# Moving half of the closing products, the mask and the rope tables to GpSimd, and rearranging the work around them

## Chip, cores and metric

The kernel runs on one core of one Trainium2 chip. The metric is the device time of one execution in microseconds, lower being better. All data is float32 unless it says bf16.

## What is computed

Eight sublayers, one after the other, each adding to a residual stream X of 2048 tokens by 128 channels: attention with 16 heads and product-key experts (L0), attention and experts (L1), phasor memories and a two-layer windowed transformer (L2), a state-space mixer and experts (L3). The change touches L0 attention, both parts of L2 and the L3 mixer. The memories of L2, cut to what matters:

```python
k, v = x @ Wk, x @ Wv                      # x: normed stream, 16 heads x 64 = 1024 channels
# per channel, two phasors: one of the position, one of the key
pos_angle = t * freqs
key_angle = 10.0 * k
mem  = cumsum(v * binder, axis=time)       # for cos and sin of both angles
out  = real(mem * probe) / sqrt(t + 1)     # closing product with cos and sin
y    = gate-weighted sum of both, @ Wo
```

The transformer, twice: shift half of the channels by one token, project to q, k, v; normalize q and k, scale them (`q_scale`, `k_scale`), turn them by rotary tables; attend within a window of 64 and the one before, under a mask; project; then a gated feed-forward layer. The mixer ends in `y * rsqrt(mean(y * y) + eps) * norm_w`, over 256 channels.

## The kernel before

Tokens lie in 16 tiles of 128 (`NT`) or 4 blocks of 512 (`NB`). Each sublayer is a run of blocks of code. In one, each engine (TensorE, ScalarE, VectorE, GpSimd, and SyncE for transfers) has its own program, executed in order, and semaphores carry the dependences: `wait_ge` holds an engine's queue. Between blocks stands a barrier of all engines, and each `sublayer` scope adds one more.

**The memories (`l2_memories`, L1975 on).** 32 steps n: 8 chunks of 128 channels, for each 4 blocks of 512 tokens. TensorE projects to k and v. ScalarE makes the angles and the number of turns (`angles`, L2033 to L2045). VectorE subtracts the turns in two instructions and clamps to plus and minus pi (`reduce`: L2101, L2103, L2105, which raises `red3`). ScalarE takes the absolute value and the sines (`trig`: L2053, L2054, L2057, which raises `trig_done`). GpSimd multiplies v with cos and sin (L2085 for positions, L2086 for keys). VectorE sums over time (`scans`: four of L2113, whose first input is a constant 1 in PSUM) and multiplies the running sums with cos and sin again (`finals`, L2119, 128x2048, all four at once: the closing products). TensorE multiplies with the gated output weights (L2023). The order on VectorE is written out by hand:

```python
for n in range(N + 1):
    if n >= 1:
        finals(n - 1)
    if n + 2 < N:
        reduce(n + 2)
    if n < N:
        scans(n)
```

GpSimd's step n waits for `v_copied`, for `red3` to reach n + 2 (L2076), for `y_ready` of block n - 4 and for `trig_done` of n. At the end VectorE adds the result to X (L2094).

**The transformer.** `layernorm` loads the rope tables and scales beside it. `transpose_shifted` (a block of its own, run at the head of `l2_qkv`) transposes the stream with TensorE (L2190) into four banks, copies them out by VectorE and ScalarE (L2198, L2208), and multiplies the cos table by the scales on VectorE and the sin table on GpSimd (L2179). Then comes the block of the qkv projection (L2295). `l2_window_attention` first builds the mask on GpSimd (L2388 to L2399) and clears parts of `prob`; VectorE waits for the mask, copies a piece of it (L2493) and adds it to the scores of TensorE (L2414) in L2494.

**L0 attention.** 8 pairs of heads, 40 items (`NI`) each, in slots. Units of work that prepare the next pair (49 of them, `PREP`) are spread over the slots of the present one. The last, `row`, stands at slot 37: TensorE transposes there (L465) what VectorE split from the maxima (L686 to L696). Output units (`out`) stand 9 slots behind a block's last item.

**L3 mixer.** ScalarE squares the gated result of the scan (L3018, both halves of 128 channels); in `l3_out` TensorE sums them over channels (L3136), then projects (L3143).

Of the kernel before, what the change touches and what calls it, by code (L numbers as in the profile page):

```python
# [187 lines left out]
def l0_attention(nc, X, K, W):  # L188
# [41 lines left out]
    for p in range(PAIRS):  # L230
# [1697 lines left out]
def l2_attention(nc, X, K, W):  # L1928
# [3 lines left out]
    with sublayer(nc) as sp:  # L1932
        xn = sp.sb("xn", [P, NT, D])
        xT = sp.sb("xT", [P, T])
        pos = sp.sb("positions", [P, T])
        posi = sp.sb("positions_int", [P, NB, BANK], I32)
# [20 lines left out]
        def number(pool):  # L1957
# [4 lines left out]
            for b in range(NB):  # L1962
                nc.gpsimd.iota(posi[:, b, :], pattern=[[1, BANK]], base=b * BANK, channel_multiplier=0).then_inc(numbered, 1)
            for b in range(NB):
                pool.wait_ge(numbered, b + 1)
                nc.gpsimd.tensor_copy(pos[:, b * BANK:(b + 1) * BANK], posi[:, b, :])

        layernorm(nc, K, X, xn, xT, on_sync=load, on_pool=number)
        l2_memories(nc, X, K, xT, pos, consts, gate, freq, rs, wo, wk, wv, cs, loaded, w_loaded)
# [3 lines left out]
def l2_memories(nc, sp, X, K, xT, pos, consts, gate, freq, rs, wo, wk, wv, cs, loaded, w_loaded):  # L1973
# [9 lines left out]
    wog = sp.sb("wo_gated", [P, 2, C, D])  # L1983
    ang = sp.sb("angles", [P, 2, T])
    turns = sp.sb("turns", [P, 2, T])
    v = sp.sb("v", [P, T])
# [6 lines left out]
    names = ("one_set gated k_ready v_ready v_copied ang_pos ang_key rounded turned red1 red2 red3 abs_done trig_done prods mems finals y_ready").split()  # L1993
# [6 lines left out]
    with nc.Block() as block:  # L2000
        @block.tensor
        def _(pe):
            pe.wait_ge(w_loaded, 48)
            for s in range(N + LAG):
# [8 lines left out]
                if s >= LAG:  # L2013
# [4 lines left out]
                    pe.wait_ge(S["finals"], n + 1)  # L2018

                    for j in range(TPB):  # L2020
                        t = b * TPB + j
                        for i in range(4):
                            last = nc.tensor.matmul(psY[:, b, j * D:(j + 1) * D], prod[:, i, t * P:(t + 1) * P],  # L2023
                                                    wog[:, i // 2, u, :],
# [4 lines left out]
        def _(act):  # L2029
# [41 lines left out]
        def _(pool):  # L2071
            for n in range(N):
                b = n % NB
                pool.wait_ge(S["v_copied"], n + 1)
                if n:
                    pool.wait_ge(S["red3"], min(n + 2, N))  # L2076
# [3 lines left out]
                if n == 1:  # L2080
                    pool.wait_ge(loaded, 48)
                    for i in range(2):
                        nc.gpsimd.tensor_tensor(wog[:, i, :, :], wo[:, :, :], bcast(gate[:, i, :].unsqueeze(2), [P, C, D]), ALU.mult).then_inc(S["gated"], 1)
                two_v = bcast(v[:, blocks[b]].unsqueeze(1), [P, 2, BANK])
                nc.gpsimd.tensor_tensor(prod[:, 0:2, blocks[b]], two_v, cs[:, 0:2, shifted(b)], ALU.mult).then_inc(S["prods"], 1)  # L2085
                nc.gpsimd.tensor_tensor(prod[:, 2:4, blocks[b]], two_v, cs[:, 2:4, blocks[b]], ALU.mult).then_inc(S["prods"], 1)  # L2086

        @block.vector
        def _(dve):
# [17 lines left out]
            def scans(n):  # L2107
                b = n % NB
                for i in range(4):
# [58 lines left out]
@scoped  # L2168
def transpose_shifted(nc, sp, K, src, dst, tab, scl, tables_loaded, on_sync):

    HF = D // 2
    turned = sp.ps("turned", [P, NB, BANK])
    turned_ready = sp.sem("turned_ready")
    with nc.Block() as block:
        block.sync(on_sync)

        def scale_table(eng, i):
            table = tab[:, i, :, :, :]
            eng.tensor_tensor(table, table, bcast(scl[:, i, :, :].unsqueeze(1), [P, NT, 2, 64]), ALU.mult)  # L2179

        @block.gpsimd
        def _(pool):
            pool.wait_ge(tables_loaded, 16 * 8)
            scale_table(nc.gpsimd, 1)

        @block.tensor
        def _(pe):
            for b in range(NB):
# [1167 lines left out]
```

## Time and profile before

| | |
|---|---|
| time, median of 3 runs | 3774.2 us (3764.08 to 3778.49) |
| profiled execution, own time | 3769.54 us |
| its span | 3767.7 us |
| TensorE busy | 3169.8 us (84%) |
| VectorE busy | 2403.6 us (64%) |
| ScalarE busy | 1737.7 us (46%) |
| GpSimd busy | 1817.3 us (48%) |
| mean granted TensorE clock | 0.93 of full speed |
| memories, first scans to last addition | 2360.04 to 2683.69 us |

The shares are means over stages with different limits: a stage has to be read by itself, from the instruction that the engine with no gaps is at. The span is the profiler's; the execution's own time lies 1.8 us above it. PE is TensorE, ACT ScalarE, DVE VectorE, POOL GpSimd.

### The profile page before, as it was taken

What the parts mean: (1) busy time and instruction counts of PE and PEld (TensorE: products, weight loads), DVE (VectorE), ACT (ScalarE), POOL (GpSimd) and SP (SyncE); (2) the same over time, 40 slices, a digit from 0 to 9 for tenths busy, and PEclk for the clock granted to TensorE, in tenths of its full rate; (3) what the DMA queues carried; (4) which work ended last, traced back from release to release, by engine and by line L of the source; (5) the groups of instructions that cost most, each with busy time, mean ns of one, the idle gap of its engine ahead of it and who ended that gap; (6) DMA issues with size and microseconds to landing.
All of it is one profiled execution on the core that took longest, in us unless ns stands there. A gap on an engine that the chain in (4) does not pass through costs nothing. (4 is left out here: it accounts for less than half of the span.)

```text
span 3767.7 us, 52262 instructions
## 1 busy us (share of the span) xinstructions
PE 3169.8 (84%) x19642; PEld 1732.9 (46%) x19673; DVE 2403.6 (64%) x3843; ACT 1737.7 (46%) x2866; POOL 1817.3 (48%) x1272
## 2 busy tenths in 40 slices
PE   5999999999977798849988997667578778897898
PEld 3333333333323498822224333555347456445666
DVE  6877777777635698863114444999776676687112
ACT  2223333333335576648882223766366466223332
POOL 4567677767782587732212443434463353254000
PEclk9999999999998899979998999788889989898899
DMA  1000000000000000000001000000000100000100
GB/s 43 1 1 1 1 1 1 1 1 1 1 1 26 1 1 1 1 6 1 1 2 54 1 0 17 1 1 1 35 1 6 37 1 8 30 6 1 46 0 11
DMA packets 23513, 33.29 MB, mean 9 GB/s; under 512 B 9530, under 2 KB 19492, under 8 KB 22308
## 3 DMA queue, kind: packets, MB, share of 16 engines
q1 hardware_dynamic: 23268, 30.02, 2.4%
q8 instruction: 154, 2.52, 0.3%
q14 instruction: 91, 0.75, 0.1%
HBM read 28.24 MB, written 1.05 MB: 8 GB/s over the span
## 5 line engine op out<-in xcount | busy, mean ns | idle before, releaser
L576 POOL TENSOR_TENSOR prob_sum<-prob_sum,prob 128x1024 f32<-128x1024 f32 (+3 forms) x264 | 526.3, 1993 | 131.4 <-ACT prob L503 108.9
L503 ACT ACTIVATE prob<-ring 128x1024 f32<-128x1024 f32 (+1 forms) x320 | 286.6, 896 | 639.7 <-PE ring L400 619.2
L669 DVE TENSOR_REDUCE bank_max<-ring 128x2 f32<-128x1024 f32 (+2 forms) x320 | 335.0, 1058 | 83.2 <-PE ring L461 76.9
L397 PE MATMUL ring<-q,k 64*128 64x512 f32 (+3 forms) x1280 | 317.4, 573 | 11.9 <-issue 5.1
L416 PE MATMUL outs<-prob,v 128*64 128x512 f32 (+3 forms) x1280 | 310.3, 564 | 11.6 <-POOL prob L606 11.6
L1444 ACT ACTIVATE prob<-scores 128x1024 f32<-128x1024 f32 (+3 forms) x320 | 266.1, 894 | 42.6 <-PE scores L1385 42.4
L1024 POOL TENSOR_TENSOR all_sums<-sim_tile 128x1024 f32<-128x1024 f32 x128 | 247.8, 1966 | 60.7 <-DVE picked L1108 36.3
L1142 PE MATMUL weights<-diag_rz,picked 128*128 128x128 f32 x2048 | 243.2, 280 | 38.6 <-ACT diag_rz L1052 23.3
L1142 PEld LDWEIGHTS weights<-diag_rz,picked 128*128 128x128 f32 x2048 | 237.3, 195 | 43.4 <-ACT diag_rz L1052 23.8
L2023 PE MATMUL y<-wo_gated,prods 128*128 128x128 f32 x1024 | 167.3, 340 | 106.1 <-DVE prods L2119 106.1
L2023 PEld LDWEIGHTS y<-wo_gated,prods 128*128 128x128 f32 x1024 | 161.2, 252 | 130.8 <-DVE prods L2119 123.7
L1835 POOL TENSOR_TENSOR hidden<-hidden,weight_rows 128x512 f32<-128x512 f32 x108 | 135.4, 1268 | 175.2 <-DVE hidden L1863 89.3
L1458 POOL TENSOR_TENSOR prob<-prob,causal_k 128x256 f32<-128x256 f32 x128 | 90.0, 728 | 221.1 <-ACT prob L1444 221.0
L397 PEld LDWEIGHTS ring<-q,k 64*128 64x128 f32 x1280 | 101.7, 187 | 179.7 <-issue 111.5
L1046 ACT ACTIVATE all_exps<-all_sums,neg_best 128x512 f32<-128x512 f32 x256 | 170.5, 681 | 28.1 <-DVE picked L1108 22.7
L1108 DVE SCALAR_TENSOR_TENSOR picked<-all_sums,best,all_exps 128x512 f32<-128x512 f32 x256 | 176.5, 735 | 3.2 <-PE weights L1142 2.1
L1859 DVE TENSOR_TENSOR silu<-sigmoid,gate 128x512 f32<-128x512 f32 (+1 forms) x108 | 74.1, 686 | 153.6 <-ACT sigmoid L1798 153.5
L1647 DVE SCALAR_TENSOR_TENSOR X<-y,expert_weights,X 128x128 f32<-128x128 f32 x128 | 36.1, 344 | 207.1 <-PE y L1614 207.0
L1798 ACT ACTIVATE sigmoid<-gate 128x512 f32<-128x512 f32 (+1 forms) x108 | 64.3, 595 | 221.7 <-PE up L1739 221.7
L2404 POOL TENSOR_TENSOR prob<-prob,rden 128x1536 f32<-128x1536 f32 x32 | 88.0, 2750 | 145.9 <-DVE rden L2531 145.9
L1637 ACT ACTIVATE hidden<-gate,b 128x512 f32<-128x512 f32 x128 | 87.8, 687 | 151.6 <-PE gate L1604 151.5
L2085 POOL TENSOR_TENSOR prods<-v,cos_sin 128x1024 f32<-128x1024 f32 x32 | 64.0, 2001 | 189.6 <-DVE angles L2105 170.3
(500 smaller groups left out, 7286.0 us busy)
## 6 DMA issues: line engine op xcount, KB each, us to landing
rope_tables<-const_xpos SPq DMA_DIRECT2D x2, 2048.0 KB, 7.2
w_all<-in_L_ffn_W SPq DMA_DIRECT2D x2, 2048.0 KB, 10.7
taps_of_channel<-in_l_taps SPq DMA_DIRECT2D x1, 2048.0 KB, 7.1
w_all<-in_L_ffn_Wd SPq DMA_DIRECT2D x1, 1728.0 KB, 15.9
w_all<-in_L_ffn_Wg SPq DMA_DIRECT2D x1, 1584.0 KB, 7.0
w_all<-in_L_ffn_Wu SPq DMA_DIRECT2D x1, 1584.0 KB, 10.9
wqkv<-in_L_ffn_wqkv SPq DMA_DIRECT2D x2, 768.0 KB, 9.4
X<-in_L_attn_resid_pre SPq DMA_DIRECT2D x1, 1024.0 KB, 4.8
```

Of the source, the lines that this page charges most:

```text
L397: nc.tensor.matmul(ps[:, h * BANK:h * BANK + w], k32[r, p % 2, k * P:(k + 1) * P], q32[r, p % 2, cols], start=True, stop=False)
L416: last = nc.tensor.matmul(psZ[r, BANK - w:BANK], V[:, p % 2, k, r], prob[:, n % PROBS, h * BANK:h * BANK + w], start=(k == 0), stop=(k == ...
L503: nc.scalar.activation(prob[:, n % PROBS, :].rearrange(two, h=2)[:, :, 0:w], ring(("qk", n)).rearrange(two, h=2)[:, :, 0:w], ACT.Exp).then ...
L576: nc.gpsimd.tensor_tensor(total[:, :, BANK - w:BANK], before[:, :, BANK - w:BANK], prob[:, n % PROBS, :].rearrange(two, h=2)[:, :, 0:w], A ...
L669: nc.vector.tensor_reduce(bmax[:, :, t, j], both[:, :, 0:w], axis=AX_X, op=ALU.max).then_inc(S["dve_used"], 1)
L1024: nc.gpsimd.tensor_tensor(sums[:, n % RING, :].rearrange("p (i j) -> p i j", j=NK), bcast(simt[:, u % 2, h, :].unsqueeze(2), [P, NK, NK]), ...
L1046: nc.scalar.activation(psE[:, m % RING, :], sums[:, n % RING, i * BANK:(i + 1) * BANK], ACT.Exp, bias=nmax[:, u % 2, h:h + 1]).then_inc(S[ ...
L1108: nc.vector.scalar_tensor_tensor(out=picked[:, n % RING, half], in0=sums[:, n % RING, half], scalar=best[:, u % 2, h, TOP - 1:TOP], in1=ps ...
L1142: last = nc.tensor.matmul(psW[:, u % 2, e // TPB, (e % TPB) * P:(e % TPB + 1) * P], picked[:, n % RING, e * P:(e + 1) * P], diag[:, n % RI ...
L1444: nc.scalar.activation(prob[:, n % RING, :].rearrange(two, j=2)[:, :, 0:w], psS[:, n % 3, :].rearrange(two, j=2)[:, :, 0:w], ACT.Exp, scal ...
L1835: nc.gpsimd.tensor_tensor(h, h, cwr[:, g % 2, :], ALU.mult).then_inc(S["weighed"], 1)
L2023: last = nc.tensor.matmul(psY[:, b, j * D:(j + 1) * D], prod[:, i, t * P:(t + 1) * P], wog[:, i // 2, u, :], start=(u == 0 and j == 0 and ...
```

## The change

1. Memories. GpSimd takes the closing products of the positions (`prod[:, 0:2]`), two blocks behind; VectorE keeps those of the keys (`prod[:, 2:4]`). TensorE, ScalarE and VectorE's scans wait for both. GpSimd's wait for `red3` is gone. The gated weights lie partly in `wo`'s place, `v` in `xn`'s, and the integer positions in one block's buffer, which is refilled. Behind its last products GpSimd builds the window mask, once for both layers, and scales both rope tables.
2. Transformer. Tables are loaded during the memories (first layer) and during the feed-forward layernorm (second), and scaled by GpSimd: at the end of the memories, and beside the first layer's feed-forward. `transpose_shifted` is gone: its transposes and copies stand at the head of the qkv block, through two banks. `prob` is cleared once, beside the first layernorm. A new scope, `l2_both`, holds memories and transformer.
3. L0 attention. Preparing units are spread over two slots less (pairs 2 to 7), output units stand 11 instead of 9 slots behind.
4. L3. ScalarE squares into a small buffer, GpSimd adds the two halves, four chunks behind, and TensorE's sum over channels needs half of the matmuls.

```diff
-                s = (p - 1) * NI + i * (NI - 4) // PREP
+                s = (p - 1) * NI + i * (NI - 6) // PREP
...
-            behind_pv[p * NI + last_of[b] + 9].append(("out", p, b))
+            behind_pv[p * NI + last_of[b] + 11].append(("out", p, b))
...
+    def build_mask(self, nc, pool):
+        nc.gpsimd.memset(mask[:, :, :], 0.0).then_inc(self.masked, 1)
...
+    def scale(self, nc, pool, l):
+        pool.wait_ge(self.loaded[l], 16 * 8)
+        for i in range(2):
+            table = self.tab[:, i, :, :, :]
+            nc.gpsimd.tensor_tensor(table, table, bcast(self.scl[:, i, :, :].unsqueeze(1), [P, NT, 2, 64]), ALU.mult)
...
                     pe.wait_ge(S["finals"], n + 1)
+                    pe.wait_ge(S["finals_pos"], n + 1)
...
                     act.wait_ge(S["finals"], n - NB + 1)
+                    act.wait_ge(S["finals_pos"], n - NB + 1)
...
+            def finals(n):
+                pool.wait_ge(S["mems"], 4 * n + 2)
+                b = n % NB
+                nc.gpsimd.tensor_tensor(prod[:, 0:2, blocks[b]], mem[:, 0:2, blocks[b]], cs[:, 0:2, shifted(b)], ALU.mult).then_inc(S["finals_pos"], 1)
             for n in range(N):
                 b = n % NB
                 pool.wait_ge(S["v_copied"], n + 1)
-                if n:
-                    pool.wait_ge(S["red3"], min(n + 2, N))
                 if n >= NB:
                     pool.wait_ge(S["y_ready"], n - NB + 1)
                 pool.wait_ge(S["trig_done"], 2 * (n + 1))
...
+                if n >= 2:
+                    finals(n - 2)
                 two_v = bcast(v[:, blocks[b]].unsqueeze(1), [P, 2, BANK])
...
+            finals(N - 2)
+            finals(N - 1)
+            tables.build_mask(nc, pool)
+            tables.scale(nc, pool, 0)
...
             def finals(n):
                 b = n % NB
                 dve.wait_ge(S["mems"], 4 * (n + 1))
-                nc.vector.tensor_tensor(prod[:, :, blocks[b]], mem[:, :, blocks[b]], cs[:, :, shifted(b)], ALU.mult).then_inc(S["finals"], 1)
+                nc.vector.tensor_tensor(prod[:, 2:4, blocks[b]], mem[:, 2:4, blocks[b]], cs[:, 2:4, shifted(b)], ALU.mult).then_inc(S["finals"], 1)
...
-            dve.wait_ge(S["mask_ready"], 1)
...
+            def squares_summed(q):
+                pool.wait_ge(S["squared"], q + 1)
+                nc.gpsimd.tensor_tensor(squares[:, chunk(q)], sq[:, q % 2, 0, :], sq[:, q % 2, 1, :], ALU.add).then_inc(S["sq_summed"], 1)
```

## Rows read from the trace of the kernel before

**Rows 1.** Busy time by windows: window, its length, busy time of each engine (instructions), granted clock, DMA.
```profile
30.00:1000.00 970.00, 928.94 (x5522) 363.75 (x5552) 735.65 (x836) 305.25 (x353) 659.79 (x439) 0.98 0.00 1
...
2360.00:2676.00 316.00, 211.96 (x1102) 174.39 (x1102) 312.94 (x247) 201.66 (x235) 136.04 (x64) 0.82 0.00 1
```

**Rows 2.** Groups by line in the memories: busy us, mean ns; idle before, releaser.
```profile
L2085 POOL TENSOR_TENSOR prods<-v,cos_sin 128x1024 f32<-128x1024 f32 x32 | 64.0, 2001 | 189.6 <-DVE angles L2105 170.3 <-ACT cos_sin L2057 19.3
```

**Rows 3.** Timeline of VectorE, one steady step: start us, length us, instruction.
```profile
2484.49 4.56 DVE L2113 TENSOR_TENSOR_SCAN mems<-ones,prods 128x512 f32<-128x512 f32 x4
2489.08 2.29 DVE L2119 TENSOR_TENSOR prods<-mems,cos_sin 128x2048 f32<-128x2048 f32 x1
2491.29 1.22 DVE L2101 SCALAR_TENSOR_TENSOR angles<-turns,angles 128x1024 f32<-128x1024 f32 x1
2492.54 1.23 DVE L2103 SCALAR_TENSOR_TENSOR angles<-turns,angles 128x1024 f32<-128x1024 f32 x1
2493.80 0.69 DVE L2105 TENSOR_SCALAR angles<-angles 128x1024 f32<-128x1024 f32 x1
2494.41 4.80 DVE L2113 TENSOR_TENSOR_SCAN mems<-ones,mems,prods 128x512 f32<-128x512 f32 x4
```

**Rows 4.** Timeline of ScalarE and GpSimd in the same step.
```profile
2484.68 1.06 ACT L2053 ACTIVATE turns<-angles 128x1024 f32<-128x1024 f32 x1 [3.05 <-DVE angles L2105]
2484.70 2.00 POOL L2085 TENSOR_TENSOR prods<-v,cos_sin 128x1024 f32<-128x1024 f32 x1 [6.02 <-DVE angles L2105]
...
2486.59 1.14 ACT L2057 ACTIVATE cos_sin<-turns,round_and_half_pi 128x1024 f32<-128x1024 f32 x1
2486.66 2.19 POOL L2086 TENSOR_TENSOR prods<-v,cos_sin 128x1024 f32<-128x1024 f32 x1
```

**Rows 5.** Timeline of VectorE and GpSimd in the first step.
```profile
2360.04 4.56 DVE L2113 TENSOR_TENSOR_SCAN mems<-ones,prods 128x512 f32<-128x512 f32 x4
...
2363.97 2.00 POOL L2085 TENSOR_TENSOR prods<-v,cos_sin 128x1024 f32<-128x1024 f32 x1
...
2364.64 3.48 DVE L2119 TENSOR_TENSOR prods<-mems,cos_sin 128x2048 f32<-128x2048 f32 x1
...
2365.93 4.23 POOL L2086 TENSOR_TENSOR prods<-v,cos_sin 128x1024 f32<-128x1024 f32 x1
...
2368.04 3.20 DVE L2101 SCALAR_TENSOR_TENSOR angles<-turns,angles 128x1024 f32<-128x1024 f32 x1
...
2373.15 4.80 DVE L2113 TENSOR_TENSOR_SCAN mems<-ones,mems,prods 128x512 f32<-128x512 f32 x4
```

**Rows 6.** Timeline of VectorE at the end of the memories.
```profile
2656.09 4.80 DVE L2113 TENSOR_TENSOR_SCAN mems<-ones,mems,prods 128x512 f32<-128x512 f32 x4
...
2671.51 4.80 DVE L2113 TENSOR_TENSOR_SCAN mems<-ones,mems,prods 128x512 f32<-128x512 f32 x4
...
2682.57 1.12 DVE L2094 SCALAR_TENSOR_TENSOR X<-y,rsqrt_t,X 128x128 f32<-128x128 f32 x4 [0.83 <-PE y L2023]
```

**Rows 7.** Timeline at the start of layers 0 and 1.
```profile
2697.02 0.58 ACT L2208 COPY hT<-turned 64x512 f32<-64x512 f32 x1
...
2707.13 1.19 PE L2295 MATMUL qkv<-wqkv,hT 128*128 128x512 f32 x1 [9.37 <-PEq L57]
...
2970.05 4.52 POOL L2179 TENSOR_TENSOR rope_tables<-rope_tables,qk_scales 128x2048 f32<-128x2048 f32 x1 [39.84 <-POOLq L57]
...
2977.42 1.19 PE L2295 MATMUL qkv<-wqkv,hT 128*128 128x512 f32 x1 [5.42 <-PEq L57]
```

**Rows 8.** Timeline at the start of the window attention of layer 0.
```profile
2785.11 2.08 PE L2414 MATMUL scores<-kT,qT 64*128 64x128 f32 x16 [1.92 <-PEq L57]
...
2788.65 0.43 DVE L2493 COPY masked_scores<-mask 128x512 f32<-128x512 f32 x1 [10.74 <-POOL mask L2399]
```

**Rows 9.** Waits of TensorE in L0 attention: us in total, times, longest.
```profile
PE ring L465 <- DVE neg_max_parts L696: 17.3, 7, 3.7
```

**Rows 10.** Timeline of TensorE at the start of L3's output block.
```profile
3440.57 3.55 PE L3136 MATMUL sum_of_squares<-ones,mixed_squares 128*128 128x2 f32 x16 [5.49 <-PEq L57]
```

More of the change, by code:

```diff
@@ L1930, in l2_attention, with l2_both @@
+def l2_both(nc, X, K, W):
+    with sublayer(nc) as sp:
+        tables = RopeTables(sp, W)
+        l2_attention(nc, X, K, W, tables)
+        l2_transformer(nc, X, K, W, tables)
+def l2_attention(nc, X, K, W, tables):
     C = 8
@@ L1962, in number, with l2_memories @@
             for b in range(NB):
[L1963 to L1966, printed above, removed]
+                if b:
+                    pool.wait_ge(numbered, 2 * b)
+                nc.gpsimd.iota(posi[:, :], pattern=[[1, BANK]], base=b * BANK, channel_multiplier=0).then_inc(numbered, 1)
+                pool.wait_ge(numbered, 2 * b + 1)
+                nc.gpsimd.tensor_copy(pos[:, b * BANK:(b + 1) * BANK], posi[:, :]).then_inc(numbered, 1)
         layernorm(nc, K, X, xn, xT, on_sync=load, on_pool=number)
-        l2_memories(nc, X, K, xT, pos, consts, gate, freq, rs, wo, wk, wv, cs, loaded, w_loaded)
+        l2_memories(nc, X, K, xT, v, pos, consts, gate, freq, rs, wo, wk, wv, cs, loaded, w_loaded, tables)
 @scoped
-def l2_memories(nc, sp, X, K, xT, pos, consts, gate, freq, rs, wo, wk, wv, cs, loaded, w_loaded):
+def l2_memories(nc, sp, X, K, xT, v, pos, consts, gate, freq, rs, wo, wk, wv, cs, loaded, w_loaded, tables):
     C = 8
@@ L1992, in l2_memories @@
     psOne = sp.ps("ones", [P, BANK])
-    names = ("one_set gated k_ready v_ready v_copied ang_pos ang_key rounded turned red1 red2 red3 abs_done trig_done prods mems finals y_ready").split()
+    names = ("one_set gated k_ready v_ready v_copied ang_pos ang_key rounded turned red1 red2 red3 abs_done trig_done prods mems finals finals_pos y_ready").split()
     S = {n: sp.sem(n) for n in names}
@@ L2000, in l2_memories @@
     with nc.Block() as block:
+        block.sync(tables.load(0))
         @block.tensor
@@ L2283, in l2_qkv, with shifted_copy @@
     with nc.Block() as block:
+        block.sync(load_wo)
+        def shifted_copy(copy, b):
+            lo = b * BANK
+            copy(hT[0:HF, lo:lo + BANK], psT[0:HF, b % 2, :])
+            return copy(hT[HF:D, lo + 1:lo + BANK + 1], psT[HF:D, b % 2, :])
         @block.tensor
         def _(pe):
-            pe.wait_ge(tables_loaded, 16 * 8)
-            for t in range(NT + 2):
+            for b in range(NB):
+                if b >= 2:
+                    pe.wait_ge(S["h_by_dve" if b % 2 == 0 else "h_by_act"], 1)
+                for j in range(TPB):
+                    last = nc.tensor.transpose(psT[:, b % 2, j * P:(j + 1) * P], Y[:, b * TPB + j, :], K.ident[:, :])
+                last.then_inc(S["h_turned"], 1)
+            for t in range(NT + 2):
+                if t < NT and t % TPB == 0:
+                    pe.wait_ge(S["h_by_dve"], t // TPB // 2 + 1)
+                    if t >= TPB:
+                        pe.wait_ge(S["h_by_act"], (t // TPB + 1) // 2)
+                if t == 2:
+                    pe.wait_ge(S["h_by_dve"], 2)
+                    pe.wait_ge(S["h_by_act"], 2)
                 if t < NT:
@@ L2310, in _ @@
         def _(act):
+            for b in (1, 3):
+                act.wait_ge(S["h_turned"], b + 1)
+                shifted_copy(nc.scalar.copy, b).then_inc(S["h_by_act"], 1)
             for t in range(NT + 2):
@@ L2572, in l2_geglu, with _ @@
     with nc.Block() as block:
+        if next_tables:
+            @block.gpsimd
+            def _(pool):
+                next_tables.scale(nc, pool, l + 1)
         @block.tensor
@@ L2961, in _ @@
                     gated(q - 2)
+                if q >= 4:
+                    squares_summed(q - 4)
             gated(NT - 2)
             gated(NT - 1)
+            for q in range(NT - 4, NT):
+                squares_summed(q)
         @block.tensor
@@ L3134, in _ @@
                     t = b * TPB + j
-                    for c in range(2):
-                        last = nc.tensor.matmul(psM[:, b % 2, 2 * j:2 * j + 2], squares[:, c, t * P:(t + 1) * P], K.ones[:, 0:2], start=(c == 0), stop=(c == 1))
+                    last = nc.tensor.matmul(psM[:, b % 2, 2 * j:2 * j + 2], squares[:, t * P:(t + 1) * P], K.ones[:, 0:2], start=True, stop=True)
                 last.then_inc(S["ms_ready"], 1)
```

155 lines of the change are left out of this document (67 added, 88 removed).

## Prediction

> **What bounds the kernel now.** I read the table of stages by windows first [rows 1]. L0 attention is TensorE's (929 of 970 us busy). The memories stage (`l2_memories`, 2360 to 2676 us) is VectorE's: 313 of its 316 us are busy, while GpSimd has 136. The diff's largest edit is there, so I went on to the groups by line [rows 2] and then to the instructions of one block in order of time [rows 3, 4].
>
> A block n of 512 tokens costs VectorE, from the start S of one block's scans to the next: four scans, the closing products (L2119, 2.29 us on 128x2048), two reductions (L2101, L2103), the clamp (L2105). From 2484.49 to 2494.41 that is 9.92 us [rows 3]. Over the 28 steady steps, from 2373.15 [rows 5] to 2656.09 [rows 6], it is 282.9 / 28 = 10.10 us each. No gap is left, so the step is VectorE's queue.
>
> GpSimd's two products stand exactly in the shadow of the scans: they start 0.2 us after S and end at S + 4.4, and the engine then idles, 170 us in all behind L2105 [rows 2, 4]. What the reader is to see is why that matters [rows 5]. In the first step GpSimd was late and ran outside the scans. L2085 ran 2363.97 to 2365.97; VectorE's closing products, issued at 2364.64, took 3.48 instead of 2.29 us, so they waited 1.3. L2086, issued at 2365.93, took 4.23 instead of 2.19 [rows 4]: it waited for VectorE. L2101, issued at 2368.04, took 3.20 instead of 1.22: it waited until GpSimd ended at 2370.16 and then needed 1.08. The engines alternate whole instructions; they don't share. The scans, whose first input is a constant in PSUM, keep 4.56 to 4.80 us with GpSimd beside them [rows 3, 4]. So that step took 13.11 us (2360.04 to 2373.15).
>
> The Trainium skill, SBUF — State Buffer, Who interferes with whom, has this as a rule: a VectorE instruction with two SBUF inputs and a GpSimd instruction that reads SBUF exclude each other for the whole instruction, and the one that issues first wins. Its Perfetto Trace Analysis page, Optimizing Scalar/DVE Operations, warns that moving work between these two might therefore not help. By that rule the moved half is paid for again wherever it meets VectorE outside the scans, and the trace agrees (the 4.23 and 3.20 us).
>
> **The change, part by part.**
>
> *Memories, steady steps.* Half of the closing products moves to GpSimd: VectorE saves half of 2.29, about 1.1 us a block, and GpSimd gains a third product of the size of L2085 (2.0). The diff also removes GpSimd's wait on `red3` (L2076), which was what held its products back to the scans. What holds them now is `trig_done`. ScalarE starts block n+2's three functions 0.2 us after S_n and ends them at S_n + 3.24 (2486.59 + 1.14 - 2484.49) [rows 4]; with 0.15 us of signal GpSimd starts at S + 3.4. Its queue is then: closing products of n, products of n+2. I walk one step with durations of rows 3 and 5:
> - S + 3.4 to 5.4: GpSimd, closing products (2.0).
> - The scans end at S + 4.8; VectorE's half of the closing products waits until 5.4, ends 6.5 (1.1).
> - GpSimd's first product waits, 6.5 to 8.5. L2101 waits until 8.5, ends 9.6 (1.08).
> - GpSimd's second product, 9.6 to 11.7 (2.1). L2103 waits until 11.7, ends 12.8.
> - The clamp (0.61 to the next start) gives S' = S + 13.45.
>
> GpSimd is empty from 11.7 until the next 3.4, so nothing pushes it back into the shadow: the pattern repeats. ScalarE and TensorE, busy 202 and 212 of 316 us now [rows 1], under 7 us a block, fit in 13.45. The price is 13.45 - 10.10 = 3.35 us, times 28 = +94 us. The first step was already contended: 0. The last three steps have no reduction left: VectorE's products 1 to 2 us shorter, -2. Bounds of a step: never disturbed, 4.7 + 1.1 + 1.25 + 1.26 + 0.61 = 8.95 (-1.15); most that alternation could cost, three GpSimd products all between VectorE's instructions, 8.95 + 6.1 = 15.05 (+4.95). I take 13.45, since only the start at S + 3.4 fits the wait in the code.
>
> The same skill's Perfetto Trace Analysis page, GPSIMD Engine Instruction, advises timing GpSimd by start-to-start spacing, not by the listed span. Here that is 1.96 for L2085 against 2.00 listed; by it the sum would fall by some 3 us, which changes nothing.
>
> *End of the memories.* GpSimd gets the mask and both table scalings behind its last product. From the last scans' start T = 2671.51 the stage now ends at T + 12.2 (2682.57 + 1.12) [rows 6]. New: GpSimd's closing products end T + 4.4, the mask 2.5 (now at most 3.5, 2785.1 to 2788.65, with the clearing of `prob`, which moves elsewhere) [rows 8], two scalings of 4.5 [rows 7]: T + 16.2. So +4. SyncE's eight transfers for the tables have 300 us of cover here; the shared transfer queue is empty. The one posi buffer makes iota and cast alternate: 0 to +0.5 under the layernorm, taken as 0. An extra scope is one more barrier: +1 (blocks stand about 1.2 us apart).
>
> *Transformer, start of a layer.* The block of its own for transposing, with the scalings, goes. Layer 0: first qkv matmul at 2707.13; ScalarE ends bank 1's copies at 2697.6 (2697.02 + 0.58), one more bank of transposes is 0.9, so 2698.5: -8.5. Layer 1: 2977.42, its block starts at 2970.05; transposes and copies of some 3 us give -4.5 (bounds -3 to -5) [rows 7]. The scalings of layer 1 move under the gated feed-forward, where GpSimd is idle for 40 us; at most one 0.4 us meeting with VectorE: 0. The mask, twice: VectorE starts at 2788.65 behind it, while the scores are there at 2787.2 (2785.11 + 2.08), and the copy that stands first hides behind their matmuls. The sum L2494 could then start at 2787.2 instead of 2789.0 (2788.65 plus most of 0.43): -1.75 each, -3.5 [rows 8].
>
> *L0 attention.* The preparing units end two slots earlier, so the split of the maxima is ready sooner. TensorE waits for it 17.3 us in 7 waits [rows 9]; six, of 2.3, lie at the starts of pairs 2 to 7 (pair 1's spacing is unchanged): at most -13.7. Two slots are over 4.6 us of TensorE, more than 2.3. I take -10, since denser units load VectorE (736 of 970 us) and GpSimd; bounds -14 to +4. The later `out` units cost nothing.
>
> *L3.* GpSimd adds the halves of the squares, TensorE drops half of L3136: only the first group (3.55 us) [rows 10] stands on the path, -1.8. The additions at the scan's end +1.3. Sixteen additions of about 0.35 us can block VectorE, 0 to +5, taken +2. Sum +1.5.
>
> Sum: +94 - 2 + 4 + 1 - 8.5 - 4.5 - 3.5 - 10 + 1.5 = +72. On the profiled execution's own 3769.5 us (span 3767.7 and 1.8 around it) that is 3842; it stands 4.7 below the median of the three runs, 3774.2, whose own spread (3764 to 3778) is larger. I predict 3842.
>
> **The rivals.**
> 1. *No collision* (the change does what it promises on VectorE): steps of 8.95, -1.15 x 28 = -32; all terms but the steps' +94 sum to -22; 3769.5 - 32 - 22 = 3715. For it: of 32 blocks all but the first two and one at the end show no collision now. Against it: they are those that `red3` keeps in the scans, and GpSimd's 6.1 us no longer fit in 4.7 in any case. It decides only if a product beside L2101 costs it under 0.3 us (a quarter of that row's length), where it costs 2.0 [rows 5]. Chance 0.08.
> 2. *GpSimd stays in the shadow, only what overflows it collides*: 8.95 + (6.1 - 4.7) = 10.35 a step, +0.25 x 28 = +7; 3769.5 + 7 - 22 = 3754, just about no change. For it: if GpSimd had a lasting backlog it would run through the scans. Against it: with a backlog, alternation lets it do five instructions in a step where it needs three, so the backlog drains. Chance 0.12.
> 3. *GpSimd later than S + 4.8* (ScalarE's functions slip): all three products collide, 15.05 a step, +139 - 22 = 3886. Against it: ScalarE idles 3.0 us before each [rows 4]. Chance 0.06.
>
> Forecast 0.74.
>
> **How the numbers follow.** The forecast's own range is 3822 to 3862 (L0 and L3 bounds, a tenth of the steps' +94). Outside it I reach down to 3788, which is a step that collides half as often (+47 instead of +94, L0 at its best: 3769.5 + 47 - 22 - 4 = 3790), and up to 3876, most of the way to rival 3. Rivals 1 and 2, together 0.2, stay out. A change under 0.5% (19 us) can't be told from none here: slower 0.80 (forecast and rival 3), same 0.11 (rival 2, nearly all), faster 0.09 (rival 1 and the edge of 2).
>
> **What would show it.** Right: L2101 and L2103 near 3.1 us in the mean, the clamp near 0.69, GpSimd's first product near 3.1, scans unchanged, steps of 13.4, some 414 us from the first scans to the last addition to X, where there are 323.7. L465's wait down to about 4 us. First qkv matmul 4.2 us after the transposes begin. Wrong: L2101 still at 1.22 (rival 1), or VectorE's idle time rising instead of its instructions' lengths, which would mean a semaphore and not the port.

## The result and the profile after

The changed kernel takes 3843.8 us in the median of four runs (3840.5 to 3848.9), the kernel before 3772.9 (four runs, 3764.1 to 3778.5): a ratio of 1.0191, interval 1.0171 to 1.0210. It is slower by 1.9%. The prediction was 3842, in a range of 3788 to 3876. The profiled execution after took 3844.6 us (span 3842.9), so the two traces differ by 75.1 us.

I read the changed kernel first where the prediction put nearly all of its sum: the groups of the memories by line, 2330 to 2790 us (line, engine, shapes, count, then busy us, mean ns, and the idle time before them with its releaser). L2191 and L2134 are the two halves of the closing products, L2151 and L2152 the products with `v` (before L2085 and L2086), L2171 and L2173 the reductions (L2101, L2103), L2175 the clamp (L2105).

```profile
L2185 DVE TENSOR_TENSOR_SCAN mems<-ones,mems,prods 128x512 f32<-128x512 f32 x96 | 115.2, 1261 | 0.0
L2152 POOL TENSOR_TENSOR prods<-v,cos_sin 128x1024 f32<-128x1024 f32 x32 | 98.6, 3082 | 0.0
L2151 POOL TENSOR_TENSOR prods<-v,cos_sin 128x1024 f32<-128x1024 f32 x32 | 93.5, 2923 | 19.2 <-ACT cos_sin L2116 19.2
L2173 DVE SCALAR_TENSOR_TENSOR angles<-turns,angles 128x1024 f32<-128x1024 f32 x32 | 93.0, 2906 | 1.1
L2171 DVE SCALAR_TENSOR_TENSOR angles<-turns,angles 128x1024 f32<-128x1024 f32 x32 | 91.7, 2867 | 11.8 <-ACT turns L2103 11.8
L2134 POOL TENSOR_TENSOR prods<-mems,cos_sin 128x1024 f32<-128x1024 f32 x32 | 65.0, 2031 | 150.5 <-ACT cos_sin L2116 110.3 <-DVE mems L2185 40.2
L2191 DVE TENSOR_TENSOR prods<-mems,cos_sin 128x1024 f32<-128x1024 f32 x32 | 57.4, 1794 | 1.1
```

VectorE still has no idle time inside the steps (the 11.8 us before the reductions lie ahead of the first scans, at 2332 to 2351 us). The instructions themselves grew: both reductions take 2.9 us where they took 1.22, GpSimd's first product 2.92 where it took 2.00 [rows 2]. One steady step in order of time (start us, length us, instruction), the counterpart of [rows 3, 4]:

```profile
2475.41 4.80 DVE L2185 TENSOR_TENSOR_SCAN mems<-ones,mems,prods 128x512 f32<-128x512 f32 x4
2478.88 2.00 POOL L2134 TENSOR_TENSOR prods<-mems,cos_sin 128x1024 f32<-128x1024 f32 x1 [5.20 <-ACT cos_sin L2116]
2480.24 1.72 DVE L2191 TENSOR_TENSOR prods<-mems,cos_sin 128x1024 f32<-128x1024 f32 x1
2480.84 2.98 POOL L2151 TENSOR_TENSOR prods<-v,cos_sin 128x1024 f32<-128x1024 f32 x1
2481.89 3.02 DVE L2171 SCALAR_TENSOR_TENSOR angles<-turns,angles 128x1024 f32<-128x1024 f32 x1
2483.79 3.16 POOL L2152 TENSOR_TENSOR prods<-v,cos_sin 128x1024 f32<-128x1024 f32 x1
2484.94 3.08 DVE L2173 SCALAR_TENSOR_TENSOR angles<-turns,angles 128x1024 f32<-128x1024 f32 x1
2488.06 0.69 DVE L2175 TENSOR_SCALAR angles<-angles 128x1024 f32<-128x1024 f32 x1
2488.67 4.80 DVE L2185 TENSOR_TENSOR_SCAN mems<-ones,mems,prods 128x512 f32<-128x512 f32 x4
```

The reader is to see the zigzag: the two engines' instructions overlap in the listing, but each pair ends about one undisturbed length apart. GpSimd ends at 2480.88, VectorE 1.08 later (2481.96), GpSimd 1.86 later (2483.82), VectorE 1.09 later (2484.91), and so on. The listed length holds the wait in it. The step is 13.26 us, against 10.10 in the mean before; the one of [rows 3] took 9.92, because its scans took 4.56 instead of 4.80.

Over the whole stage the first and the last scans give the sum (VectorE, four moments):

```profile
2354.27 4.56 DVE L2185 TENSOR_TENSOR_SCAN mems<-ones,prods 128x512 f32<-128x512 f32 x4
2369.51 4.80 DVE L2185 TENSOR_TENSOR_SCAN mems<-ones,mems,prods 128x512 f32<-128x512 f32 x4
...
2740.92 4.80 DVE L2185 TENSOR_TENSOR_SCAN mems<-ones,mems,prods 128x512 f32<-128x512 f32 x4
...
2754.44 4.80 DVE L2185 TENSOR_TENSOR_SCAN mems<-ones,mems,prods 128x512 f32<-128x512 f32 x4
```

2369.51 to 2740.92 are the 28 steady steps: 371.4 us, 13.26 each, where it was 282.9. With the other marks, all in us, the whole difference of the two spans is accounted for:

| stretch | before | after | difference | forecast |
|---|---|---|---|---|
| to GpSimd's first number of a position (end of L0, L1, layernorm begins) | 2326.7 | 2321.1 | -5.6 | -10 |
| from there to the first scans | 33.3 | 33.2 | -0.1 | 0 |
| first step | 13.1 | 15.2 | +2.1 | 0 |
| 28 steady steps | 282.9 | 371.4 | +88.5 | +94 |
| last two steps | 15.4 | 13.5 | -1.9 | -2 |
| last scans to the next stage's first instruction | 13.4 | 17.7 | +4.4 | +5 |
| from there to the first qkv matmul | 22.2 | 13.9 | -8.4 | -8.5 |
| rest of the transformer | 550.0 | 540.0 | -10.0 | -8 |
| L3 before the scan | 93.4 | 98.2 | +4.8 | 0 |
| L3's scan, and from there to the end | 417.2 | 418.6 | +1.4 | +1.5 |
| sum | | | +75.2 | +72 |

Start of layer 0, the counterpart of [rows 7]: the transposes and the qkv matmuls are now in one block, and the second follows the first by 4.3 us.

```profile
2781.76 1.94 PE L2316 MATMUL turned<-ident,y 128*128 128x128 f32 x8 [17.37 <-PEq L57]
...
2786.09 6.18 PE L2333 MATMUL qkv<-wqkv,hT 128*128 128x512 f32 x10
```

Start of the window attention, the counterpart of [rows 8]: the masked sum (L2520) starts 2.5 us after the scores' matmuls begin (2866.56 - 2864.10), where it took 3.9 (2788.99 - 2785.11). The copy ahead of it doesn't hide behind the matmuls, as the prediction had it, but follows them, and the gain is 1.4 a layer instead of 1.75.

```profile
2864.10 2.08 PE L2442 MATMUL scores<-kT,qT 64*128 64x128 f32 x16 [1.93 <-PEq L57]
2866.22 0.43 DVE L2519 COPY masked_scores<-mask 128x512 f32<-128x512 f32 x1 [9.33 <-PE scores L2442]
2866.56 1.22 DVE L2520 TENSOR_TENSOR masked_scores<-scores,mask 128x1024 f32<-128x1024 f32 x1
```

### The profile page after: what moved, and what is told of

It reads as the page before. It is cut to its first block and busy times, and to the rows that moved or that the text cites. A ratio compares the mean times of both kernels' runs of the same rounds, so it can differ in the third digit from the quotient of the medians.

```text
span 3842.9 us, 52315 instructions
## 1 busy us (share of the span) xinstructions
PE 3190.4 (83%) x19641; PEld 1748.8 (46%) x19641; DVE 2475.8 (64%) x3841; ACT 1735.0 (45%) x2866; POOL 1956.0 (51%) x1317
## 5 line engine op out<-in xcount | busy, mean ns | idle before, releaser
L416 PE MATMUL outs<-prob,v 128*64 128x512 f32 (+3 forms) x1280 | 305.5, 556 | 19.8 <-POOL prob L606 19.8
L2081 PE MATMUL y<-wo_gated,prods 128*128 128x128 f32 x512 | 120.5, 380 | 175.3 <-DVE prods L2191 165.0
L2081 PEld LDWEIGHTS y<-wo_gated,prods 128*128 128x128 f32 x512 | 104.7, 285 | 199.2 <-DVE prods L2191 188.2
L1401 PE MATMUL outs<-prob,v_and_ones 128*32 128x512 f32 (+3 forms) x1280 | 151.5, 546 | 1.1 <-POOL prob L1458 1.1
## 6 DMA issues: line engine op xcount, KB each, us to landing
w_all<-in_L_ffn_Wd SPq DMA_DIRECT2D x1, 1728.0 KB, 15.8
```

The costliest lines, as they stand in the source:

```text
L416: last = nc.tensor.matmul(psZ[r, BANK - w:BANK], V[:, p % 2, k, r], prob[:, n % PROBS, h * BANK:h * BANK + w], start=(k == 0), stop=(k == ...
L1401: last = nc.tensor.matmul(psO[g * Q:(g + 1) * Q, BANK - w:BANK], V[:, t, g, :], prob[:, n % RING, g % 2 * BANK:g % 2 * BANK + w], start=(t ...
```

## Experiments

What stood to be shown: that the loss is the alternation of VectorE and GpSimd and not a semaphore; which of the two edits in the memories causes it; and what the other edits are worth. S is again the start of a block's scans. The steady step is the mean of the 28 from the second scans to the thirtieth. The ratios are to the kernel before as run beside each experiment: a median of 3771.4 us for the first four, 3774.2 for the quarter moved and for the two kernels compared on L3's squares; the others stand beside a single 3771.1.

### The wait put back into the changed kernel

```
             for n in range(N):
                 b = n % NB
                 pool.wait_ge(S["v_copied"], n + 1)
+                if n:
+                    pool.wait_ge(S["red3"], min(n + 2, N))
```

> The changed kernel with one edit undone: GpSimd waits for red3 (block n+2) again, so that its three products start with VectorE's scans. Theory (exclusion by whole instructions at the port that both engines use): GpSimd works from S+0.2 to S+6.3, only the last 1.5 us stand outside the 4.8 us of scans, the step is 6.3+1.1+1.25+1.25+0.6=10.5 us instead of 13.3, so 28 x 2.75 = 77 us less than the changed kernel: about 3767, within 0.5% of the kernel before. L2101's and L2103's counterparts fall back to 1.22 us each. Rival (the longer chain of semaphores over two blocks is what costs): the chain is not shortened, so the time stays at 3844 or rises.

Measured: 3757.3 us (3753.0 to 3759.6), ratio to the kernel before 0.9958 (0.9941 to 0.9974). One line takes back the whole loss and more. One step of it, VectorE and GpSimd:

```profile
2480.56 4.56 DVE L2187 TENSOR_TENSOR_SCAN mems<-ones,prods 128x512 f32<-128x512 f32 x4
2480.78 2.00 POOL L2134 TENSOR_TENSOR prods<-mems,cos_sin 128x1024 f32<-128x1024 f32 x1 [4.33 <-DVE angles L2177]
...
2484.69 2.19 POOL L2154 TENSOR_TENSOR prods<-v,cos_sin 128x1024 f32<-128x1024 f32 x1
2485.15 2.81 DVE L2193 TENSOR_TENSOR prods<-mems,cos_sin 128x1024 f32<-128x1024 f32 x1
2487.89 1.21 DVE L2173 SCALAR_TENSOR_TENSOR angles<-turns,angles 128x1024 f32<-128x1024 f32 x1
```

L2153 and L2154 are the products with `v` here, L2193 VectorE's closing products. GpSimd starts 0.22 us after the scans, not 3.47, and has 6.1 us to do where the scans cover 4.7. Only VectorE's closing products meet it (2.81 us for 1.1 of work); the reductions are back at 1.21. The steady step is 10.44 (2365.70 to 2658.09 over 28): 8.95 undisturbed and 1.5 of overflow. The profiled execution is 85.0 us shorter than that of the changed kernel, 79.0 of it in the steady steps, 3.1 in the first step and 3.1 in L3 before the scan (below), so the stage explains all but 3 us of the pair. The expected time, 3767, was some 10 us too long: it had 77 us for the steady steps and nothing for the other two.

### The wait taken out of the kernel before, nothing else

```
                 pool.wait_ge(S["v_copied"], n + 1)
-                if n:
-                    pool.wait_ge(S["red3"], min(n + 2, N))
```

> The kernel before with one edit: GpSimd no longer waits for red3. Nothing moves between engines. Theory (exclusion): GpSimd's two products run from S+3.4; the closing products wait until S+5.4, the second product until 7.5, L2101 until 9.6, the step is about 12.6 us instead of 10.1: +70 us, 3843. Rival (the moved closing product is what costs, and an earlier GpSimd is harmless or good): 3773 or less.

Measured: 3845.2 us (3840.2 to 3853.2), ratio 1.0198 (1.0177 to 1.0218). The removed wait alone, without a product moved and without any other edit, costs as much as the whole change, which has some 20 us of gains beside it (below). Here GpSimd has two products instead of three, but VectorE keeps the whole closing product:

```profile
2477.03 4.80 DVE L2111 TENSOR_TENSOR_SCAN mems<-ones,mems,prods 128x512 f32<-128x512 f32 x4
...
2480.45 2.00 POOL L2083 TENSOR_TENSOR prods<-v,cos_sin 128x1024 f32<-128x1024 f32 x1 [6.40 <-ACT cos_sin L2057]
2481.87 2.73 DVE L2117 TENSOR_TENSOR prods<-mems,cos_sin 128x2048 f32<-128x2048 f32 x1
2482.40 4.23 POOL L2084 TENSOR_TENSOR prods<-v,cos_sin 128x1024 f32<-128x1024 f32 x1
2484.52 3.20 DVE L2099 SCALAR_TENSOR_TENSOR angles<-turns,angles 128x1024 f32<-128x1024 f32 x1
2487.75 1.23 DVE L2101 SCALAR_TENSOR_TENSOR angles<-turns,angles 128x1024 f32<-128x1024 f32 x1
```

The releaser in brackets is ScalarE's last function, and the start is S + 3.42, the same as in the changed kernel. The 4.23 and 3.20 us are to the digit those of the contended first step before [rows 5]: that step was a sample of what every step becomes without the wait. Steady step 12.60 (2376.52 to 2729.19), +2.5 on 10.10.

### Everything but the memories' steps

The changed kernel with `finals` whole on VectorE and the wait in place; the tables, the mask, the merged blocks, L0's two numbers and L3's squares as changed.

> The changed kernel with the memories' steps as before: all closing products on VectorE and the wait for red3 back; everything else of the change stays (mask and tables on GpSimd, merged transposes, L0 spacing, L3 squares). Theory: steps of 10.1 us, so 3844 - 28 x 3.2 = about 3752, that is 0.5 to 0.6% faster than the kernel before. Rival (the smaller parts bring nothing, or cost): 3773 or more.

Measured: 3749.3 us (3747.1 to 3750.8), ratio 0.9942 (0.9925 to 0.9958), and again in five runs on another chip 3754.1 (3752.5 to 3757.8), ratio 0.9946 (0.9932 to 0.9960):

> The same kernel as e3_all_but_memory_steps in more rounds, beside the one without the L3 edit on one chip: 3749.3 was measured, ratio 0.9942 to the kernel before. Every theory expects 3747 to 3752 here; what it tells is the difference to e10_rest_without_l3, expected within 2 us.

The rest of the change is a gain of 20 to 22 us. The forecast had -20 for it (-22 for all terms but the steps, of which -2 were the last steps' lighter products).

This kernel has one collision of its own. GpSimd is through with its products early, so the scaling of the tables starts before VectorE is at its last closing products but one (L2180; the one ahead of it took 3.62, the last 2.29):

```profile
2659.90 6.09 DVE L2180 TENSOR_TENSOR prods<-mems,cos_sin 128x2048 f32<-128x2048 f32 x1
```

GpSimd's first scaling (L1956) starts at 2659.34 and needs 4.5 us; VectorE's products, issued 0.56 later, wait for it and take 6.09 instead of 2.29. The last two steps are 19.2 us here, where they are 15.4 in the kernel before. In the changed kernel GpSimd comes to the scaling behind all of VectorE's products, and the collision isn't there.

### More GpSimd work: a product done twice

```
                 nc.gpsimd.tensor_tensor(prod[:, 0:2, blocks[b]], two_v, cs[:, 0:2, shifted(b)], ALU.mult).then_inc(S["prods"], 1)
```

is preceded in the changed kernel by the same instruction with a semaphore `again` of its own, and a wait on it. It writes the same values a second time.

> The changed kernel, in which GpSimd multiplies v by the position's cosine and sine twice in each step (same values written again). Theory (every GpSimd product outside the scans costs its full length, because VectorE's clamp is excluded too): step 13.3 + 2.0 = 15.3 us, +57 us on the profile's 3843, the clamp L2175 grows from 0.75 to some 2.7 us. Rival 1 (only two-input instructions are excluded): the fourth GpSimd instruction runs beside clamp and scans, the time stays. Rival 2 (semaphores): the time stays, VectorE idles instead.

Measured: 3892.0 us (one run), steady step 14.97 (2371.24 to 2790.29), +1.70 for a fourth product of 2.0. The new product pushes the last one (L2154) onto the clamp (L2177):

```profile
2487.68 3.16 POOL L2154 TENSOR_TENSOR prods<-v,cos_sin 128x1024 f32<-128x1024 f32 x1
2488.84 2.55 DVE L2177 TENSOR_SCALAR angles<-angles 128x1024 f32<-128x1024 f32 x1
```

The clamp, 0.69 us alone, takes 2.55. It has one tensor as input, not two, and is held up all the same: GpSimd ends at 2490.84, the clamp 0.55 later.

### GpSimd busy, but only writing

Three clearings of 768 columns of an unused tile between GpSimd's two products with `v`, in the changed kernel.

```
+                for r in range(3):
+                    if n or r:
+                        pool.wait_ge(S["cleared"], 3 * n + r)
+                    nc.gpsimd.memset(dead[:, :], 0.0).then_inc(S["cleared"], 1)
```

> The changed kernel with more work for GpSimd: between its two products with v, three memsets of 768 columns each on an unused buffer (about 2.3 us a step). They read nothing from SBUF. Theory (two readers of SBUF exclude each other; a GpSimd instruction that only writes blocks no two-input instruction): L2173's counterpart runs beside the memsets in 1.22 us, the second product comes too late to catch it and slips into the scans. The step falls from 13.3 to about 11.3 us, 56 us less than the changed kernel in spite of more work: near 3786. If the clamp is held up by the memsets too, or the product still comes ahead of it, the step stays near 13.4. Rival (whatever GpSimd does outside the scans costs its length): the step grows by about 2 us, as in the run with the product done twice, to 3890.

Measured: 3839.5 us (one run; neither 3786 nor 3890), steady step 13.32 (2367.06 to 2740.07). The step is as long as without the clearings, and what fills it is different:

```profile
2480.73 3.02 DVE L2176 SCALAR_TENSOR_TENSOR angles<-turns,angles 128x1024 f32<-128x1024 f32 x1
...
2482.61 2.32 POOL L2156 MEMSET dead<- 128x768 f32 x3
...
2483.79 1.22 DVE L2178 SCALAR_TENSOR_TENSOR angles<-turns,angles 128x1024 f32<-128x1024 f32 x1
...
2484.90 2.18 POOL L2157 TENSOR_TENSOR prods<-v,cos_sin 128x1024 f32<-128x1024 f32 x1
...
2485.05 2.59 DVE L2180 TENSOR_SCALAR angles<-angles 128x1024 f32<-128x1024 f32 x1
```

The second reduction (L2178), 3.08 us in the changed kernel, runs at 1.22 beside the clearings, which take 0.77 each (median of all 96: 0.74). The product that they delayed then meets the clamp, which takes 2.59 instead of 0.69. So the reduction's 1.9 us were moved, not saved. Two things follow: the length of the step depends on how much GpSimd reading falls outside the scans, not on which VectorE instruction it falls beside; and a GpSimd instruction that reads nothing didn't hold up a reduction. That doesn't hold for the clamp. In one step only, the third, the clearings reach it. The clamp starts at 2380.41 beside the second clearing, which ends at 2380.76, and ends 0.55 later (2381.31), as it did behind GpSimd's product; it takes 0.90 instead of 0.69. The third clearing starts at 2380.82 and takes 1.16, the longest of all 96: it ends 0.67 after the clamp. It is one meeting, but there the two took turns.

The Trainium skill, SBUF — State Buffer, Who interferes with whom, says both: a VectorE instruction with two SBUF inputs contends with GpSimd's reads and not with one that only writes, and `tensor_scalar` can take the shared pair as well. The traces agree (1.22 us for the reduction beside the clearings; 2.55 and 2.59 for the clamp beside a product).

### A quarter moved, with the wait

Put in numbers, the theory is: step = VectorE's own time + GpSimd's reading outside the scans. It should then hold for a split not yet tried. Here the wait is back and only `prod[:, 0:1]` is GpSimd's, `prod[:, 1:4]` VectorE's.

> GpSimd's wait on the third reduction is back, and only a quarter of the closing products (one of four banks of rows, 128x512) is on GpSimd instead of half; everything else as in the changed kernel. Theory (two-input instructions of the two engines exclude each other whole, the scans are free): GpSimd starts at S + 0.2 and works 1.0 + 2.0 + 2.2 = 5.2 us, to S + 5.4, so 0.6 us lie outside the scans; VectorE's closing products of three quarters take 1.7, they wait until 5.4 and end at 7.1, and the two reductions and the clamp (3.1) follow: a step of 10.15 to 10.25, no better than the 10.10 of the kernel before, where 10.44 was measured with half moved and the wait back. The stage's time is then that of the kernel before and the kernel is at 3750 to 3753. Rival (only the number of GpSimd instructions meeting VectorE counts, not their length): the step stays at 10.4, 3757. Rival (moved work is saved, the collision is only the missing wait): 9.6 a step, 3735.

```profile
2483.32 4.80 DVE L2187 TENSOR_TENSOR_SCAN mems<-ones,mems,prods 128x512 f32<-128x512 f32 x4
2483.54 1.09 POOL L2134 TENSOR_TENSOR prods<-mems,cos_sin 128x512 f32<-128x512 f32 x1 [4.88 <-DVE angles L2177]
...
2486.55 2.19 POOL L2154 TENSOR_TENSOR prods<-v,cos_sin 128x1024 f32<-128x1024 f32 x1
2488.16 2.20 DVE L2193 TENSOR_TENSOR prods<-mems,cos_sin 128x1536 f32<-128x1536 f32 x1
2490.28 1.21 DVE L2173 SCALAR_TENSOR_TENSOR angles<-turns,angles 128x1024 f32<-128x1024 f32 x1
```

Steady step 10.07 (2362.50 to 2644.46), against 10.10 before and 10.44 with half moved: GpSimd ends at S + 5.42 and VectorE's three quarters take 2.20 us for 1.65 of work. The measured time is 3746.8 us (3738.8 to 3752.5), ratio 0.9931 (0.9916 to 0.9946), below the expected 3750 to 3753; its four runs lie in two pairs, 3739 and 3742, twice 3752. The kernel that moves nothing took 3754.1 beside them (3752.5 to 3757.8), 7.3 more in the median. The steady steps give 1.0 of this (281.96 us for the 28, against 282.96). The traces show 2.3 more around them: the quarter's first step is 0.6 shorter (12.7, 13.2) and its last two 5.6 (13.6, 19.2: there the products of VectorE don't meet a scaling), while from the last scans to the next stage it takes 3.9 longer (17.3, 13.4). The other 4 are about the scatter between executions told below, and stay open. All steps together:

| kernel | VectorE alone | GpSimd's reading outside the scans | sum | measured step |
|---|---|---|---|---|
| before | 10.1 | 0 | 10.1 | 10.10 |
| quarter moved, wait | 9.5 | 0.6 | 10.1 | 10.07 |
| half moved, wait | 8.95 | 1.5 | 10.45 | 10.44 |
| nothing moved, no wait | 10.1 | 0.6 + 2.2 | 12.9 | 12.60 |
| changed: half moved, no wait | 8.95 | 0.7 + 2.0 + 2.2 | 13.8 | 13.26 |
| changed, one product twice | 8.95 | 0.7 + 2.0 + 2.0 + 2.2 | 15.8 | 14.97 |

The third column is how far GpSimd's reading that began beside the scans reaches over their end, plus the undisturbed lengths of the instructions behind it. The sum is exact where one meeting takes place. It is too long by about 0.3 for each further meeting (0.3, 0.5 and 0.8 in the last three rows). The lengths fit this, since an instruction that waited needs some 0.15 less once it is let in: a reduction 1.09 after GpSimd's end where it takes 1.22 alone, a product 1.86 and 2.04 after VectorE's end where it takes 2.00 and 2.19.

### L0 attention: both edits, and the spacing alone

In the kernel before, `NI - 6` for `NI - 4` and `+ 11` for `+ 9` (both), or the first alone.

> The kernel before with the change's two edits of L0 attention alone (preparing units over two slots less, output units two slots later). The memories then begin 5.6 us earlier than in the kernel before (2321.1 instead of 2326.7), as in the changed kernel; TensorE's wait L465 on L696 is 3.7 us in one wait, and some 10 us of waits for GpSimd's masks (L416 on L606) have come in. Rival (those waits come from elsewhere in the change): start of the memories earlier by the full 13.7 us.

> The kernel before with the spacing of the preparing units alone. Theory (an idle TensorE had let GpSimd catch up; taken away, GpSimd's masks are late): the waits L416 on L606 are some 10 us here as well, and the start of the memories is earlier by about 6 us. Rival (the later output units bring the new waits): no such waits, start earlier by 10 to 14 us.

Measured, one run each: 3763.2 us with both, 3768.2 with the spacing alone, 3771.1 for the kernel before beside them. The waits of TensorE in L0 (us in total, times, longest), first in the changed kernel:

```profile
PE outs L416 <- POOL prob L606: 10.0, 14, 1.0
...
PE ring L465 <- DVE neg_max_parts L696: 3.7, 1, 3.7
```

and in the kernel with the spacing alone:

```profile
PE ring L461 <- DVE bank_max L669: 14.0, 18, 4.1
PE outs L416 <- POOL prob L606: 12.7, 14, 1.0
...
PE ring L465 <- DVE neg_max_parts L696: 3.7, 1, 3.7
```

L465 fell from 17.3 us to 3.7 as forecast [rows 9], by 13.6, but a wait for GpSimd's last piece of `prob` rose from 1.4 to 10.0 (12.7 without the outputs' edit). About 8.6 of the 13.6 us came back in it, and it comes with the spacing of the units, not with the later outputs. The wait of L461 for `bank_max`, 5.6 us before, rose too: to 14.0 with the spacing alone, 10.1 with both edits alone, 6.6 in the changed kernel. The mark behind L0 and L1 is when GpSimd numbers the positions. In the three traces with L0 as before (before, the lone wait, the lone L3 edit) it stands at 2326.7 to 2326.9, with the spacing alone at 2325.4, which is 1.4 earlier and not the 6 expected. In the nine with both edits it stands from 2316.5 to 2325.3, median 2319.1. Two of the nine, of one and the same kernel on two chips:

```profile
L2020 POOL IOTA positions_int<- x4: 555/555/555, 2317.1 to 2321.0; 128x512 int32 x4
```

```profile
L2020 POOL IOTA positions_int<- x4: 554/554/555, 2325.3 to 2329.2; 128x512 int32 x4
```

So both edits are worth some 7.7 us, and a single trace tells them to no better than about 4. What each of the two is worth by itself stays open: the spacing alone was seen once.

### L3: the squares added on GpSimd, alone

The L3 edit put into the kernel before, and, from the other side, taken out of the kernel with everything but the memories' steps.

> The kernel before with the L3 edit alone. From the scan's first expansion to the first sum of squares the kernel before has 90.1 us, the changed one 92.1. Theory (the additions on GpSimd delay it and VectorE a little and add a tail): about 92 us here, and from there to the end of the program within 2 us of before. Rival (the 2 us come from the granted clock alone): 90 us.

> The kernel with the memory steps as before and all else changed, but with the squares of the last layer summed on TensorE as before. The L3 edit alone moved the way from the scan's first instruction to the end by 0.0 us (+1.7 to the first sum, -1.7 behind it), so this kernel should be within 2 us of the one that has the L3 edit: 3749. If the sixteen additions on GpSimd do hold up VectorE in the scan, it is 1 to 5 us faster: 3744 to 3748.

Measured: 3772.2 us (one run) beside 3771.1; the other way, without the L3 edit, 3751.5 (3750.1 to 3761.1, ratio 0.9947, 0.9934 to 0.9961) beside 3754.1 (3752.5 to 3757.8). In the trace of the lone edit the first sum of squares comes 1.7 us later after the scan's start (3353.1 to 3444.8, where 3350.5 to 3440.5 were 90.0), and the way from it to the end is as much shorter (325.5, 327.2). It is nothing within what can be told.

## Why the prediction was right, and where it was not

- **Steady steps.** Said: VectorE and GpSimd alternate from S + 3.4, 13.45 us a step, +94. Measured: from S + 3.47, 13.26 and +88.5. The walk held instruction by instruction: VectorE's closing products end at S + 6.55 (said 6.5), GpSimd's first product at 8.41 (8.5), the first reduction at 9.50 (9.6), the second product at 11.54 (11.7), the second reduction at 12.61 (12.8). The order is right and each round some 0.05 shorter; 5 us in sum. The length of the waiting instructions, VectorE's missing idle time and the two runs with the wait put back and taken out show the cause. Of the two edits in the memories it is the removed wait: alone +2.5 a step, while the moved products with the wait in place cost +0.34.
- **Why the wait mattered.** Without it nothing tied GpSimd to the scans: the releaser is ScalarE's `trig_done`, 3.4 us after S, for work that the wait used to hold until the next scans, 6.7 us later. Starting it earlier brought nothing, since VectorE had no gap in which it waited for these products [rows 3].
- **First step.** Said: already contended, 0. It lengthened by 2.1 (15.24, was 13.11). The mis-sized term: that step too has a third GpSimd product, 2363.12 to 2366.10, and the clamp waited for the next one (2367.22, 2.37 us).
- **End of the memories** -1.9 and +4.4 (said -2, +5 with the barrier); **start of layer 0** -8.4 (-8.5); **rest of the transformer** -10.0 (-8). The masks gave 1.4 a layer instead of 1.75, layer 1's start 4.3 instead of 4.5 (from its first transpose to its first qkv matmul 7.4 us before, 3.1 after), 7.1 together. The other 2.9 can be put down to no single edit, and part of it is scatter: the same stretch takes 537.5 to 544.5 us in the eight traces with the changed transformer (median 541.0) and 548.5 to 551.5 in the five without it (median 550.0), 9.0 apart. From the first scans to the last addition to X it is 411.3 us (said 414).
- **L0.** Said -10. The step that failed is that nothing would take the place of L465's wait: L416's wait for GpSimd did, 8.6 us of it. The single pair of traces shows -5.6, the median of nine -7.7. The bounds (-14 to +4) held. The range given for the forecast alone, 3822 to 3862, is not what its bounds add up to: with L0, L3 and a tenth of the steps they reach from 3826 to 3868.
- **L3 before the scan.** Not in the sum at all: +4.8. Here is the granted clock of TensorE in the first 20 us of the projections (window, length, busy us of PE, PEld, DVE, ACT, POOL, clock, DMA), before, after, and in the kernel with a product done twice:

```profile
3257.00:3277.00 20.00, 19.92 (x66) 10.76 (x67) 13.62 (x9) 6.82 (x11) 11.40 (x8) 0.91 0.00 1
```

```profile
3326.00:3346.00 20.00, 19.88 (x55) 10.70 (x56) 12.21 (x9) 6.83 (x11) 11.38 (x8) 0.67 0.00 1
```

```profile
3379.00:3399.00 20.00, 19.52 (x66) 10.73 (x67) 13.36 (x9) 6.82 (x11) 11.38 (x8) 0.91 0.00 1
```

  TensorE is as busy, but at 0.67 of the full clock it gets 55 matmuls through instead of 66. So TensorE spent more of these 20 us at the lower of its two levels (1.2 and 2.4 GHz) in that one execution. The third kernel contains the whole change and takes 93.3 us for the stretch, so the change can do without the loss. Whether it makes the loss likelier is open. The five traces with the transformer as before have 0.91 to 0.92 here and 93.4 to 93.6 us; of the eight with the changed one, four have 0.90 to 0.92 and 93.2 to 93.8 us, three 0.83 to 0.84 and 94.9 to 95.1, and the changed kernel's own is the eighth. What sets it off was not tried.
- **L3's scan and after**: +1.4 (said +1.5), and 0.0 in the lone edit.

In sum, against the forecast: the steps came 5.5 cheaper and the transformer 2 cheaper; the first step cost 2.1, L0 4.4 and L3's front 4.8 more, the last term in one execution only as far as its size goes. That the medians (+70.9) lie 1.1 from the forecast +72 is in part luck, because such misses cancel. Rivals 1 and 2 (3715, 3754) asked that a product beside a reduction cost it little, or that GpSimd stay in the scans; both reductions at 2.9 us and a start at S + 3.47 refute them. Rival 2's arithmetic, overflow alone, is what happens once the wait is back: it gave 10.35 a step, 10.44 was measured. Rival 3 (15.05) needed all three products outside; the first lies with 1.3 of its 2.0 us inside.

The best kernels of the study are those that leave the memories' steps nearly alone: nothing moved (3749.3 and 3754.1) or a quarter moved with the wait in place (3746.8), 0.5 to 0.7% under the kernel before. A kernel that moves nothing and also keeps the scaling behind VectorE's last products was not run.

## What to carry to other kernels

A wait that looks superfluous, since the data are there before it, may be what times one engine's work into the shadow of another's. Before removing it, ask what the earlier start will run beside, and look for a first or last step of the loop where it is already missing: its lengths are those of the loop without it. Work moved between VectorE and GpSimd pays only as far as it fits beside instructions that don't exclude GpSimd; in the six kernels of the table the price was VectorE's own time plus all GpSimd reading outside that shadow, whatever it fell beside, less some 0.3 us for each meeting after the first. The same holds for work put at the end of a loop, as the scaling of the tables shows.

## What the runs showed of the hardware that I had not expected

- The clamp, an in-place operation on one tensor, is excluded by a GpSimd product as fully as an instruction with two inputs: 0.69 us alone, 2.55 to 2.59 beside one.
- A GpSimd clearing beside a reduction left the reduction at 1.22 us. In the one place where a clearing met the clamp, they took 1.16 and 0.90 us instead of 0.74 and 0.69.
- The same kernel reaches the end of L1 at 2317.1 us in one execution and at 2325.3 in another, on another chip, and TensorE's granted clock at the start of the same projections was 0.67 in one kernel and 0.91 in another. Terms of 5 us in a kernel of 3770 need several traces.
